# Scan layer: normalisations applied by ScalarE from factors made on GpSimd, and its tiles doubled

## The edit

ScalarE applies all three normalisations as scale times x plus shift, tile by tile. GpSimd makes the factors rstd and shift (minus mean times rstd). The RMS factor is worked out from the variance of z (the mean square of xn is var times rstd squared), so that hn is made from z directly, and the squares and sums go. xn and the copy to X go: ScalarE writes X. GpSimd adds the bias lnb to X ahead of time (xl), beside xb. xb, xl, y, z, hn and the factors have two buffers each, and the loops over batches are unrolled. The diff's core:

```diff
         @block.tensor
         def _(pe):
             def project(b):
-                pe.wait_ge(ht_kept, b + 1)
-                pe.wait_ge(o_ready, b + 1)
+                if b:
+                    pe.wait_ge(o_ready, b)
+                if b >= 3:
+                    pe.wait_ge(ht_kept, b - 2)
                 for n in (1, 2, 3, 0):
-                    if n == 0:
-                        pe.wait_ge(y_made, b + 1)
+                    if n == 0 and b:
+                        pe.wait_ge(y_made, b)
                     for half in range(2):
                         c = slice(half * HALF, (half + 1) * HALF)
                         last = pe.matmul(pw[n][:, c], M["w1d"][:, n, :], M["XT"][:, b, c], start=True, stop=True)
                     last.then_inc(projected, 1)
 
             def project_out(b):
-                pe.wait_ge(o_ready, b + 2)
+                pe.wait_ge(o_ready, b + 1)
                 for t in range(NT):
                     last = pe.matmul(pout[:, t * P:(t + 1) * P], o[:, t * P:(t + 1) * P], M["w1d"][:, 4, :],
                                      start=True, stop=True)
                 last.then_inc(out_ready, 1)
 
-            def flip_h(b, keys):
+            def flip_h(b):
                 pe.wait_ge(h_ready, b + 1)
-                pe.wait_ge(evacuated, keys)
+                pe.wait_ge(evacuated, 2 * min(b + 3, B))
+                if b:
+                    pe.wait_ge(ht_kept, b)
                 for t in range(NT):
-                    last = pe.transpose(ph[:, t * P:(t + 1) * P], hn[:, t, :], M["identF"][:])
+                    last = pe.transpose(ph[:, t * P:(t + 1) * P], hn[b % 2][:, t, :], M["identF"][:])
                 last.then_inc(h_flipped, 1)
 
-            project(0)
-            project_out(0)
-            with pe.Fori(0, B - 1) as b:
-                project(b + 1)
-                project_out(b + 1)
-                flip_h(b, b * 2 + 3)
-            flip_h(B - 1, 2 * B)
+            for b in range(B):
+                project(b)
+                project_out(b)
+                if b >= 2:
+                    flip_h(b - 2)
+            flip_h(B - 2)
+            flip_h(B - 1)
 
         @block.scalar
         def _(act):
             act.activation(warm[:], M["norm"][:], ACT.Sigmoid)
-            act.sem_inc(ht_kept, 2)
 
             def keep(b):
                 act.wait_ge(projected, b * 4 + 1)
-                act.wait_ge(o_ready, b + 1)
+                if b:
+                    act.wait_ge(o_ready, b)
                 act.activation(k[:], pw[1][:], ACT.Copy).then_inc(evacuated, 1)
                 act.wait_ge(projected, b * 4 + 3)
                 act.activation(beta[:], pw[3][:], ACT.Sigmoid, bias=M["bbeta"][:, 0:1]).then_inc(evacuated, 1)
 
+            def spread(dst, src, scale, shift, b, done):
+                for t in range(NT):
+                    last = act.activation(dst[:, t, :], src[:, t, :], ACT.Identity, scale=scale[b % 2][:, t:t + 1],
+                                          bias=shift[b % 2][:, t:t + 1])
+                last.then_inc(done, 1)
+
+            def apply_z(b):
+                act.wait_ge(factored1, b + 1)
+                if b >= 2:
+                    act.wait_ge(h_ready, b - 1)
+                spread(z[b % 2], y[b % 2], rstd1, shift1, b, z_ready)
+
+            def apply_x(b):
+                act.wait_ge(factored2, b + 1)
+                spread(M["X"][:, b], z[b % 2], rstd2, shift2, b, x_ready)
+
+            def apply_h(b):
+                act.wait_ge(factoredh, b + 1)
+                if b >= 2:
+                    act.wait_ge(h_flipped, b - 1)
+                spread(hn[b % 2], z[b % 2], rstdh, shifth, b, h_ready)
+
             def keep_h(b):
                 act.wait_ge(h_flipped, b + 1)
                 act.activation(M["HT"][:, b, :], ph[:], ACT.Copy, scale=M["norm"][:, 0:1]).then_inc(ht_kept, 1)
 
             keep(0)
-            with act.Fori(0, B - 1) as b:
-                keep(b + 1)
-                keep_h(b)
+            keep(1)
+            for b in range(B):
+                apply_z(b)
+                if b:
+                    keep_h(b - 1)
+                if b + 2 < B:
+                    keep(b + 2)
+                apply_x(b)
+                apply_h(b)
             keep_h(B - 1)
 
         @block.gpsimd
         def _(pool):
+            ch = Chain(pool, chain_p)
+
             def residual(b):
 
-                bo = M["bo"][:].unsqueeze(1).broadcast_to([P, NT, P])
-                pool.wait_ge(y_made, b + 1)
-                apart(pool, M["passed"])
-                pool.tensor_tensor(xb[:], M["X"][:, b], bo, ALU.add).then_inc(xb_ready, 1)
-
-            def factors(b):
-                for n in range(SETS):
-                    rms = n == SETS - 1
-                    make_rstd(pool, chain_p, rstd[:], ms[:] if rms else mv[:, :, 1],
-                              tmp[:], M["minus_half"][:, 0:NT], 1.0 / P if rms else 1.0,
-                              RMS_EPS if rms else LN_EPS, NT, stats_ready, rstd_ready, b * SETS + n, M["passed"])
+                wide = lambda m: m[:].unsqueeze(1).broadcast_to([P, NT, P])
+                if b >= 2:
+                    pool.wait_ge(y_made, b - 1)
+                pool.tensor_tensor(xb[b % 2][:], M["X"][:, b], wide(M["bo"]), ALU.add).then_inc(xb_ready, 1)
+                if b >= 2:
+                    pool.wait_ge(z_done, b - 1)
+                pool.tensor_tensor(xl[b % 2][:], M["X"][:, b], wide(M["lnb"]), ALU.add).then_inc(xl_ready, 1)
+
+            def factors_z(b):
+                pool.wait_ge(measured1, b + 1)
+                if b >= 2:
+                    pool.wait_ge(z_ready, b - 1)
+                make_factors(pool, ch, rstd1[b % 2], shift1[b % 2], mv[0][b % 2], tmp, M["minus_half"], NT, factored1)
+                pool.wait_ge(factored1, b + 1)
+
+            def factors_x(b):
+
+                pool.wait_ge(measured2, b + 1)
+                if b >= 2:
+                    pool.wait_ge(h_ready, b - 1)
+                make_factors(pool, ch, rstd2[b % 2], shift2[b % 2], mv[1][b % 2], tmp, M["minus_half"], NT, factored2)
+                ch.do(pool.tensor_tensor(power[:], mv[1][b % 2][:, :, 1], rstd2[b % 2][:], ALU.mult))
+                ch.do(pool.tensor_tensor(power[:], power[:], rstd2[b % 2][:], ALU.mult))
+                ch.do(pool.tensor_scalar(power[:], power[:], RMS_EPS, None, ALU.add))
+                ch.do(pool.tensor_tensor(tmp[:], power[:], M["minus_half"][:, 0:NT], ALU.pow))
+                ch.do(pool.tensor_tensor(rstdh[b % 2][:], rstd2[b % 2][:], tmp[:], ALU.mult))
+                pool.wait_ge(factored2, b + 1)
+                pool.tensor_tensor(shifth[b % 2][:], shift2[b % 2][:], tmp[:], ALU.mult).then_inc(factoredh, 1)
+                pool.wait_ge(factoredh, b + 1)
 
             residual(0)
-            with pool.Fori(0, B - 1) as b:
-                residual(b + 1)
-                factors(b)
-            factors(B - 1)
+            residual(1)
+            for b in range(B):
+                factors_z(b)
+                factors_x(b)
+                if b + 2 < B:
+                    residual(b + 2)
 
         @block.vector
         def _(dve):
-            dve.sem_inc(y_made, 1)
-            dve.sem_inc(o_ready, 1)
-            OWN, SCAN = 11, 2
-
-            def recurrence(b, ch):
-
-                def inputs():
-                    dve.wait_ge(evacuated, b * 2 + 1)
-                    dve.wait_ge(projected, b * 4 + 2)
-                    ch.do(dve.tensor_tensor(kv[:], k[:], pw[2][:], ALU.mult))
-
-                def recur():
-                    dve.wait_ge(evacuated, b * 2 + 2)
-                    ch.do(dve.tensor_tensor_scan(state[:], beta[:], kv[:], 0.0, ALU.mult, ALU.add))
-
-                def outputs():
-                    dve.wait_ge(projected, b * 4 + 4)
-                    dve.tensor_tensor(o[:], state[:], pw[0][:], ALU.mult).then_inc(o_ready, 1)
-                return lambda: (inputs(), recur(), outputs())
-
-            def norms(b, ch, next_recurrence):
+            ch = Chain(dve, chain_d)
+
+            def recur(b):
+                dve.wait_ge(evacuated, b * 2 + 1)
+                dve.wait_ge(projected, b * 4 + 2)
+                ch.do(dve.tensor_tensor(kv[:], k[:], pw[2][:], ALU.mult))
+                dve.wait_ge(evacuated, b * 2 + 2)
+                if b:
+                    dve.wait_ge(out_ready, b)
+                ch.do(dve.tensor_tensor_scan(state[:], beta[:], kv[:], 0.0, ALU.mult, ALU.add))
+                dve.wait_ge(projected, b * 4 + 4)
+                dve.tensor_tensor(o[:], state[:], pw[0][:], ALU.mult).then_inc(o_ready, 1)
+
+            def measure(src, dst, done, b):
+                for t in range(NT):
+                    last = dve.bn_stats(stats[:, t, :], src[:, t, :])
+                ch.do(last)
+                for t in range(NT):
+                    last = dve.bn_aggr(dst[:, t, :], stats[:, t, :])
+                last.then_inc(done, 1)
```

(70 more changed lines are left out.)

## The computation

```python
o = scan(h = h * beta + k * vsum; o = q . h)        # over 1024 steps, per batch
y = x + o @ Wo + b_o
mu = y.mean(-1); var = ((y - mu) ** 2).mean(-1)
a = ln_g * (y - mu) * rsqrt(var + 1e-5) + ln_b      # norm inside the scan layer
x = _layernorm(x + a)                               # norm of the residual sum
h = rmsnorm(x, norm1_w)                             # input of the attention that follows
```

## Baseline

| | |
|---|---|
| median of 3 runs | 2143.78 us (2142.92 to 2150.47) |
| profiled execution | 2141.64 us, span 2139.8 us |
| TensorE busy | 1734.7 us (81%) |
| VectorE (DVE) busy | 1395.9 us (65%) |
| ScalarE (ACT) busy | 1124.9 us (53%) |
| GpSimd (POOL) busy | 608.3 us (28%) |
| first projection of the scan layer | 841.0 us from the span's start |
| last write of HT begins | 959.9 us |

### Its profile

One profiled execution on the slowest core, in us unless ns is written; L12 is line 12 of the kernel. 1 busy time (PEld: TensorE's weight loads), 2 busy tenths in 40 slices (PEclk: granted clock), 3 DMA queues, 4 the chain that ended last, 5 costly groups with the idle time before them and its releaser, 6 DMA issues. The chain is left out here.

```text
span 2139.8 us, 33085 instructions
## 1 busy us (share of the span) xinstructions
PE 1734.7 (81%) x10776; PEld 790.3 (37%) x10776; DVE 1395.9 (65%) x3135; ACT 1124.9 (53%) x1998; POOL 608.3 (28%) x695
## 2 busy tenths in 40 slices
PE   6799999995639973438899999999999996669990
PEld 4233333323629972223222222222222221646880
DVE  4888888852353325879887888888888860454554
ACT  4266666662425545113477777777777775332334
POOL 5034443343564542333000000000000001272662
PEclk8699999997659996757799999999999998769995
DMA  4444445513112221006011111211111100211224
GB/s 129 117 96 109 104 105 111 108 37 89 37 50 65 73 84 46 0 0 178 8 24 27 30 27 30 40 34 27 27 27 27 30 4 7 84 50 38 85 78 125
DMA packets 135327, 126.58 MB, mean 59 GB/s; under 512 B 28192, under 2 KB 117840, under 8 KB 130576
## 3 DMA queue, kind: packets, MB, share of 16 engines
q1 hardware_dynamic: 126096, 106.02, 20.9%
q0 software_dynamic: 9088, 18.70, 2.6%
HBM read 71.71 MB, written 50.84 MB: 57 GB/s over the span
## 5 line engine op out<-in xcount | busy, mean ns | idle before, releaser
L678 DVE TENSOR_REDUCE att_negmax<-att_one 128x1 f32<-128x1024 f32 x512 | 602.8, 1219 | 124.7 <-PE att_one L505 124.6
L505 PE MATMUL att_st<-in_q,in_k 96*128 96x512 bf16 x1024 | 391.6, 385 | 13.2 <-ACT att_prob L633 4.9
L505 PE MATMUL att_one<-in_k,in_q 96*128 96x512 bf16 x1024 | 360.1, 397 | 22.9 <-DVE att_negmax L678 14.3
L633 ACT ACTIVATE HT<-att_st 128x512 f32<-128x512 f32 x512 | 279.5, 596 | 150.9 <-PE att_st L505 150.7
L633 ACT ACTIVATE att_prob<-att_st 128x512 f32<-128x512 f32 x512 | 277.6, 596 | 92.2 <-PE att_st L505 92.1
L721 POOL TENSOR_TENSOR OT<-OT,att_recip 128x1024 f32 x16 | 37.7, 2355 | 788.2 <-DMA att_recip<-rsum 788.2
L505 PEld LDWEIGHTS att_st<-in_q,in_k 96*128 96x128 bf16 x1024 | 97.4, 96 | 428.4 <-ACT att_prob L633 190.5
L1024 DVE CUSTOM_DVE_ANT_0 att_junk<-att_one,band 128x387 bf16<-128x387 f32 (+1 forms) x448 | 226.7, 539 | 35.5 <-PE att_one L841 33.2
L977 ACT ACTIVATE att_prob<-att_st 128x774 f32<-128x774 f32 (+1 forms) x224 | 175.1, 787 | 118.9 <-PE att_st L866 117.7
L1664 POOL DMA_INDIRECT sent<-moe_ys,dis_target x156 | 156.7, 1005 | 156.9 <-ACT moe_ys L1784 129.0
L841 PE MATMUL att_one<-in_k,in_q 96*128 96x387 bf16 (+1 forms) x448 | 152.3, 341 | 20.8 <-DVE att_tops L1024 18.1
(11 more groups left out here) (312 smaller groups left out, 2271.7 us busy)
## 6 DMA issues: line engine op xcount, KB each, us to landing
slots<-blank SPq DMA_DIRECT2D x64, 258.0 KB, 5.0
moe_xs<-slots SPq DMA_DIRECT2D x78, 129.0 KB, 2.2
in_q<-parts SPq DMA_DIRECT2D x48, 193.5 KB
in_k<-parts SPq DMA_DIRECT2D x48, 193.5 KB
in_q<-parts SPq DMA_DIRECT2D x48, 192.0 KB
in_k<-parts SPq DMA_DIRECT2D x48, 192.0 KB
OT<-sent SPq DMA_DIRECT2D x16, 512.0 KB, 7.3
parts<-OT SPq DMA_DIRECT2D x24, 258.0 KB, 6.4
```

The lines of the kernel that those rows point to most:

```text
L505: last = pe.matmul(dst[:, c:c + n], left[:, j, r * P:(r + 1) * P], right[:, j, t0:t0 + n], start=True, stop=not masks, skip_group_check=True)
L633: act.activation(prob[r % 2][:, j, c0:c0 + n], st[:, step % 2, 0:n], ACT.Exp, scale=SCALE).then_inc(prob_ready, 1)
L678: dve.tensor_reduce(negmax[buf][:, k:k + 1], one[k % 2][:, 0:width(r)], AX.X, ALU.max, negate=True).then_inc(one_free, 1)
```

## Measured

Faster: a run takes 0.67% less time than it did.

The kernel takes 2130.47 us (median of 4 runs, 2129.34 to 2134.61) against 2144.61 us before; the ratio is 0.9933 with a 95% interval of 0.9909 to 0.9956. The forecast was 2126 us, in a range of 2117 to 2136 us.

The account below looks back on a forecast made before the run. The prediction took a loop through GpSimd's and ScalarE's queues to bound the scan stage, with laps of 20.6 us; the stage would end near 941 instead of 961 us, less 2 to 3 us for handoffs: 2126 us, range 2117 to 2136.

Parts of the forecast that it names:

- VectorE stops being the bound: Scan stage: of VectorE's 23.5 us of work in a 27.0 us period some 13 remain, so it no longer bounds.
- What was credited for it: VectorE, scan stage: applications of z, xn, hn and squares taken off, 8.9 + 8.6 + 7.0 + 5.5 = 30 us over four batches.
- The loop through GpSimd and ScalarE sets the lap: Scan stage, middle laps: the in-order queues of GpSimd (POOL) and ScalarE replace VectorE as bound, not TensorE.
- The lap's size: Middle lap: affine step and measurement 4.8, factors of z 5.4, sums 4.7, next y's factors 2.5, application 3.2; together 20.6 us.
- the second and third factors on GpSimd: Within each lap on GpSimd: both factors made from z, priced at 5.4 us per batch.
- The end of the layer: After the last affine step near 923 us: 4.8 + 5.4 + 3.2 + 3.2, transposes 2.0, write of HT 1.1, ending near 941.
- the 2 to 3 us for handoffs: Scan stage: handoffs rounded off in the pricing may take 2 to 3 us of the 20 us gain.
- The way to a slower kernel: Scan stage: queues overlap no batches, a batch costs 30.6 us, 3.6 more than before, kernel about 2158 us; slower given chance 0.03.

## Afterwards

### Why the prediction was right in the time and partly wrong in the reasons

A lap is the time from one batch's affine step on VectorE (the multiplication by lng) to the next batch's. The layer is the time from its first projection to its last write of HT: 120.0 us before the change, 104.8 us after it. A batch has three normalisations, of y (which gives z), of z (which gives X) and the last one (which gives hn); their factors are called the first, second and third here, and GpSimd makes them all.

**The main cause.** The gain of 14 us hangs on deriving the third factor from the second's variance. With the squares put back alone, and ScalarE still applying every norm, the kernel took 2145.9 us and the layer 121.1 us, as before the change (2145.3 us in the same comparison, 120.0 us). With the applications of the norms alone put back on VectorE, the kernel took 2135.5 us and the layer 106.4 us, against 2130.5 and 104.8 us for the change. With both put back, they took 2144.8 and 119.8 us. So the derived factor is worth 13 to 16 us of the layer, whichever engine applies the norms, and ScalarE's applying 1.6 us of it or less. The derivation removes more than the 2.5 us of squares and their row sums a batch: it takes away the handover from the second factor through the application of X and the squares to the third factor, behind which GpSimd, in the order of its queue, makes the next batch's factors. In one lap with the squares GpSimd stood 5.88 us for them. With the squares back, what the laps still saved against the kernel before (6.2 us in all) was paid back ahead of the first lap and behind the last (7.2 us, of which some 1.7 us go with a lower granted clock of TensorE in the second projection, 0.88 against 1.00).

**VectorE stops being the bound: right.** It was priced at 13 us of work left per batch, and the trace has 12.98 us in a lap of 22.97. But its load had not held the lap by itself: with the squares put back it had 17.5 us of work, where the kernel before has 23.5, and the lap was 26.1 us against 27.0.

**What was credited for it: wrong.** The prediction put the applications and the squares together, as 30 us taken off VectorE over four batches, 24.5 of them applications, and did not name the handover that goes with the squares. The applications are not worth their busy time. Back on VectorE they filled the time in which it would have waited for GpSimd: 21.9 us busy in a lap of 23.3, the same lap. The squares, 2.5 us a batch, cost 2.9, 3.2 and 4.4 us in the three laps and 4.0 us behind the last. What counted was the place in the chain.

**The loop through GpSimd and ScalarE sets the lap: right.** With GpSimd's two sums (of X with the biases bo and lnb, made ahead for a later batch) moved behind the next batch's first factor, and no operation changed, the middle laps fell from 23.2 and 23.0 to 19.2 and 19.3 us, the layer to 98.1 and the kernel to 2128.0 us.

**The lap's size: too low, in one term.** The middle laps were forecast at 20.6 us and measured at 23.2 and 23.0; the third lap came as forecast, at 17.0. The term is the second and third factors on GpSimd, put at 5.4 us. They took 7.5 and 7.3 us in the middle laps, where a multiplication of 128x8 elements lasted 2.06 and 1.85 us behind the scan on VectorE; in the third lap, which has no scan, such a multiplication took 0.20 us and the term 5.7 us. The rest, some 0.7 us a lap, is spread over handoffs and roundings. The sum had priced every operation on GpSimd as if VectorE were not there.

**The end of the layer: priced too high.** For the stretch from the last affine step to the end of the layer the prediction listed 19.7 us of terms, left only 18 us between its two moments (923 and 941 us), and the trace has 17.1 us. It had added the application of the second factor, which gives X, to the time of both factors, but ScalarE applies X (940.18 to 943.36) while GpSimd still makes the third factor (to 943.22).

**The time: in the range, with some luck.** The layer was forecast at 100 us, or at 102 to 103 with the 2 to 3 us for handoffs that the 2126 us contain; it took 104.8. The two middle laps were priced 5.0 us too short in all, which is more than that allowance, and the end, priced 0.9 us too long, took a part of it back. Of the error of 4.5 us in the kernel's time some 2.6 us are the layer's, 0.8 us is the kernel before, which took 2143.8 us when the forecast was made and 2144.6 us in the comparison, and the rest lies outside the layer.

**The doubled tiles: no part in it.** The prediction gave them no price, and with one buffer for y, z, hn and the factors the laps stayed 23.2, 23.2 and 17.2 us. Nor did the arrangement help by itself: with the doubled tiles, the unrolled loops and the sums ahead, but squares and applications on VectorE, the kernel took 2144.8 us. The two sums kept two buffers each in every run.

**The way to a slower kernel**, queues that overlap no batches and laps of 30.6 us, did not come: the next y is added and measured while GpSimd makes the factors.

It stays open how much of the cost of the squares another order would hide, for instance the next y's factors ahead of the third factor, or the squares ahead of the scan; neither was tried. Nor was the derived factor tried alone in the kernel before, with its loops, its single tiles and its order.

### What to carry to other kernels

When work is moved off the busiest engine, follow one lap of the loop through every engine's queue and price the longest chain; the busy time that was moved is only a bound, and here 24.5 us of moved applications were worth 1.6 us of the layer at most, while the removal of one handover a batch was worth 13 to 16. An operation of a helper engine that a later batch needs soon belongs ahead of one that it needs late: moving GpSimd's two sums alone was worth 6.8 us of the layer. And where VectorE and GpSimd work at the same time, price their operations as they run side by side, not alone.

### What the runs showed of the hardware

VectorE's scan, which reads two tiles in SBUF, and GpSimd's sums and multiplications held each other back for whole operations: the scan took 2.3 us alone and 4.44 us behind a sum, a sum 2.35 and 4.33 us behind a scan, a 128x8 multiplication 0.20 and 2.06 us. The multiplication ended with the scan (881.90 and 881.91 us), and the sum that met a scan ended 2.14 us behind it (892.52 and 890.38 us), nearly its whole length: so one stood until the other was done, and did not merely run slower. The Trainium skill, "SBUF — State Buffer", section "Who interferes with whom", says that a VectorE instruction with two inputs in SBUF contends with a GpSimd instruction that reads SBUF, and that the order of issue decides who waits. These traces agree, with the numbers above.

VectorE's application of X by a scale and a shift per partition took 5.47 us for eight tiles beside GpSimd's sums and 2.14 us without them. The Trainium skill, in the same section of "SBUF — State Buffer", names tensor_scalar among the operations that can take the shared pair of ports, under conditions on their operands; the 5.47 us agree with that.
